# A graph message-passing kernel: the attribute split moved through two PSUM banks in halves, and one tile of seven prelude super rows fetched row by row by SyncE

## What was changed

The attribute split is cut from eight parts on VectorE into 16 halves that pass through PSUM. For each half ScalarE copies it to two PSUM banks (`eP`) and to the first bf16 piece, VectorE subtracts that piece in PSUM, ScalarE casts the rest to the second piece, and VectorE subtracts that one from PSUM into the third. The half is taken up with chunk q of tabB for 16 of the 25 chunks. The squares of the node layer, before a ScalarE Square for each chunk, become a `scalar_tensor_tensor` of VectorE. The supers 24, 32, ..., 72 lose their eighth gather: SyncE loads the 128 indices and issues 128 copies of one row of 384 bytes into the ring slot, 16 rows after each of the eight spills from super f - 8 to f - 1. SyncE now waits for the end of the tabA stores ahead of the spills from super 13 on. The rest renames turn semaphores and writes the sizes of the row fetch in the loop as tables with the same values.

```diff
+PRE = tuple(range(24, 80, 8))
+NQH = 16
+        def half_at(q):
+            return next((h for h in range(NQH) if h * QB // NQH == q), None)
+        HC = XC // 2
+        eP = ps[:, 4:6, :].rearrange("p b n -> p (b n)")[:, 0:HC]
+        def half(h, g=None):
+            b = h // 2 % 2
+            rows = part[b] if g is None else piece[b][g]
+            return rows[:, (h % 2) * HC:(h % 2 + 1) * HC]
 # SyncE
             def spill_super(s):
-                sp.wait_ge(gathered[s % 2], (s // 2 + 1) * (16 * TS))
+                sp.wait_ge(gathered[s % 2], (s // 2 + 1) * (16 * TS) - 16 * sum(f <= s and f % 2 == s % 2 for f in PRE))
+                if in_prelude(s):
+                    sp.wait_ge(prow_in, 16 * P * (PRE.index(s) + 1))
                 sp.dma_start(spill[s:s + 1, :, :].rearrange("o p n -> (o p) n"), G[:, s % RS, :])\
                     .then_inc(spilled[s % RS], 16)
 ...
-                for q in range(3 * k, 3 * k + 3):
+                for q in range((2 * k - 1) * QB // NQH + 1 if k else 0, (2 * k + 1) * QB // NQH + 1):
                     store_b(q)
-                sp.wait_ge(split_done, k + 1)
+                sp.wait_ge(split_done, 2 * k + 2)
 ...
+            def prelude_fetch(f, part):
+                if part == 0:
+                    with nc.allow_non_contiguous_dma(reason="indices of single rows"):
+                        sp.dma_start(pidx[0:1, :], srcT[:, f * TS + TS - 1:f * TS + TS].rearrange("p o -> o p"))\
+                            .then_inc(pidx_in, 16)
+                    sp.wait_ge(spilled[f % RS], 16 * (f // RS))
+                    sp.wait_ge(pidx_in, 16 * (PRE.index(f) + 1))
+                    sp.sem_inc(passed, 1)
+                for j in (16 * part, 16 * part + 8):
+                    _, values = nc.values_load_multi_w_load_instructions(
+                        pidx[0:1, j:j + 8], engines=[mybir.EngineType.SP], min_val=0, max_val=NP,
+                        skip_runtime_bounds_check_because="src holds numbers of nodes")
+                    for m in range(8):
+                        sp.dma_start(G[j + m:j + m + 1, f % RS, (TS - 1) * C:TS * C], tabA[bass.ds(values[m], 1), :])\
+                            .then_inc(prow_in, 16)
+
+            for b in range(4):
+                sp.wait_ge(a_out[b], 16 * (QT + (b == 0)))
             for s in range(EARLY[-1][-1] + 1, NE):
                 spill_super(s)
+                for f in PRE:
+                    if 0 <= s - (f - 8) < 8:
+                        prelude_fetch(f, s - (f - 8))
 # GpSimd
             def gather(s, table):
-                for t in range(TS - 2 * (s in fetched)):
+                for t in range(TS - FT * (s in fetched) - in_prelude(s)):
 # ScalarE, for chunk q, e = half_at(q)
-                act.wait_ge(nrel_done, q + 1)
-                act.activation(ps[0:C, 6 + b, :], chunk, ACT.Square, accum_out=nsQ[:, q:q + 1]).then_inc(nsq_done, 1)
+                if e is not None:
+                    k = e // 2
+                    act.wait_ge(part_in[k % 2], 16 * (k // 2 + 1))
+                    if k >= 2:
+                        act.wait_ge(piece_out[k % 2], 48 * (k // 2))
+                    if e:
+                        act.wait_ge(split_done, e)
+                    act.activation(eP, half(e), ACT.Copy).then_inc(e_p0, 1)
+                    act.activation(half(e, 0), half(e), ACT.Copy).then_inc(e_p0, 1)
                 act.wait_ge(b_r1, q + 1)
                 act.activation(bbS[:, q % 3, :, 1, :], rows_b, ACT.Copy).then_inc(b_p2, 1)
+                if e is not None:
+                    act.wait_ge(e_r1, e + 1)
+                    act.activation(half(e, 1), eP, ACT.Copy).then_inc(e_p1, 1)
 # VectorE
-            for k in range(XP):
-                b = k % 2
-                ...
-                step(dve.tensor_copy(piece[b][0], part[b]))
-                ...
-                step(dve.tensor_tensor(part[b], part[b], piece[b][0], ALU.subtract))
-                ...
-                step(dve.tensor_copy(piece[b][1], part[b]))
-                ...
-                step(dve.tensor_tensor(piece[b][2], part[b], piece[b][1], ALU.subtract), split_done)
+            for q in range(QB):
+                e = half_at(q)
+                b_first(q)
+                dve.wait_ge(nrel_done, q + 1)
+                at = ps[0:C, 6 + q % 2, :]
+                dve.scalar_tensor_tensor(out=at, in0=at, scalar=0.0, in1=room[0:C, q * NQ:(q + 1) * NQ],
+                                         op0=ALU.max, op1=ALU.mult, accum_out=nsQ[:, q:q + 1]).then_inc(nsq_done, 1)
+                if e is not None:
+                    dve.wait_ge(e_p0, 2 * e + 2)
+                    step(dve.tensor_tensor(eP, eP, half(e, 0), ALU.subtract), e_r1)
+                b_last(q)
+                if e is not None:
+                    dve.wait_ge(e_p1, e + 1)
+                    step(dve.tensor_tensor(half(e, 2), eP, half(e, 1), ALU.subtract), split_done)
```

More of the change, by code:

```diff
@@ L25 @@
 RAW = 8
+PRE = tuple(range(24, 80, 8))
 FETCHED = PER - 1
-FROM, ROWS = 3, 8
+FT = 2
+ROW_SPLIT = (0, 64, P)
+FROM = (3, 0)
+ROWS = ((8, 8, 8, 8, 8, 8, 8, 8, 8, 8, 8, 8, 8, 8, 8, 8),
+        (8, 8, 8, 8, 8, 8, 8, 8, 8, 8, 8, 8, 8, 8, 8, 8))
+NQH = 16
 EARLY = ((0, 1), (2, 3), (4,), (5, 6), (7,), (8, 9), (10,), (11, 12))
@@ L64, in gnn_kernel @@
     HX = C1 + W
+    assert all(sum(ROWS[e]) == (ROW_SPLIT[e + 1] - ROW_SPLIT[e]) * FT for e in range(2))
     assert C == 96 and ED == 4 and EP == (NS + 1) * SE and NL * LC <= EP and NE % RS == 0 and NS == PER * NIT + 3
@@ L91, in gnn_kernel @@
         Gs = sb("Gs", [P, TS * C])
-        GX = sb("GX", [P, 2, C])
-        ridx = [sb(f"ridx{e}", [1, P], I32) for e in range(2)]
+        pidx = sb("pidx", [1, P], I32)
+        GX = sb("GX", [P, FT, C])
+        ridx = [sb(f"ridx{e}", [1, (ROW_SPLIT[e + 1] - ROW_SPLIT[e]) * FT], I32) for e in range(2)]
         NDR = -(-(NS + 1) // P)
@@ L234, in gnn_kernel @@
         split_done = sem("split_done")
+        e_p0 = sem("e_p0")
+        e_r1 = sem("e_r1")
+        e_p1 = sem("e_p1")
         st_pe = sem("st_pe")
@@ L243, in gnn_kernel @@
         stage_set = sem("stage_set")
-        pool_turn = sem("pool_turn")
-        dve_turn = sem("dve_turn")
-        act_turn = sem("act_turn")
         z_done = sem("z_done")
@@ L258, in gnn_kernel @@
         rows_in = [sem(f"rows_in{e}") for e in range(2)]
-        rows_turn = [sem(f"rows_turn{e}") for e in range(2)]
+        pidx_in = sem("pidx_in")
+        prow_in = sem("prow_in")
+        passed = sem("passed")
         xt_copied = sem("xt_copied")
@@ L320, in ring_step, with in_prelude @@
             return u - sum(u > v for v in SPILLED)
+        def in_prelude(s):
+            return s in PRE
         def is_fetched(s):
@@ L326, in load_rows_idx @@
         def load_rows_idx(eng, e, i):
[L328 to L331, removed]
+            with nc.allow_non_contiguous_dma(reason="indices of single rows"):
+                eng.dma_start(ridx[e][0:1, :].rearrange("o (p t) -> o p t", t=FT),
+                              srcT[ROW_SPLIT[e]:ROW_SPLIT[e + 1], bass.ds(super_at(i, FETCHED) * TS + TS - FT, FT)]
+                              .unsqueeze(0)).then_inc(ridx_in[e], 16)
         def fetch_rows(eng, e, kind, i, u):
-            if not FROM <= u < FROM + 16:
+            if not FROM[e] <= u < FROM[e] + len(ROWS[e]):
                 return
-            j = (u - FROM) * ROWS
+            j, n = sum(ROWS[e][:u - FROM[e]]), ROWS[e][u - FROM[e]]
             if j == 0:
@@ L340, in fetch_rows @@
                 eng.wait_ge(hpre_done, PER * i + 3)
-                eng.sem_inc(rows_turn[e], 1)
+                eng.sem_inc(passed, 1)
             _, values = nc.values_load_multi_w_load_instructions(
-                ridx[e][0:1, j:j + ROWS], engines=[kind], min_val=0, max_val=NP,
+                ridx[e][0:1, j:j + n], engines=[kind], min_val=0, max_val=NP,
                 skip_runtime_bounds_check_because="src holds numbers of nodes")
-            for m in range(ROWS):
-                p = 64 * e + (j + m) // 2
-                eng.dma_start(GX[p:p + 1, m % 2, :], tabA[bass.ds(values[m], 1), :]).then_inc(rows_in[e], 16)
+            for m in range(n):
+                p = ROW_SPLIT[e] + (j + m) // FT
+                eng.dma_start(GX[p:p + 1, (j + m) % FT, :], tabA[bass.ds(values[m], 1), :]).then_inc(rows_in[e], 16)
         def turn_at(i, u):
@@ L435, in _ @@
                     load_part(k + 2)
-            for q in range(3 * XP, QB):
+            for q in range((NQH - 1) * QB // NQH + 1, QB):
                 store_b(q)
@@ L551, in gathered_at @@
             def gathered_at(s):
-                return 16 * TS * (s // 2) - 32 * sum(f < s and f % 2 == s % 2 for f in fetched)
+                return 16 * TS * (s // 2) - 16 * sum(f < s and f % 2 == s % 2 for f in PRE) - 16 * FT * sum(f < s and f % 2 == s % 2 for f in fetched)
             def gather(s, table):
-                for t in range(TS - 2 * (s in fetched)):
```

(66 more changed lines are left out.)

## The program it belongs to

```python
node_feat = mlp(x, W_node, ...)                       # 12500 x 96
edge_feat = mlp(edge_attr, W_edge, ...)               # 412500 x 96
message = mlp(concat([x[src], x[dst], edge_feat], 1), W_msg, ...)
agg = segment_sum(message, dst, num_segments=12500)
out = layernorm(x + agg + node_feat)                  # over the 96 channels
```

## Baseline

| what | value |
|---|---|
| time, median of 3 runs | 4115.29 us (4112.45 to 4117.23) |
| the profiled execution: time, span | 4116.55 us, 4114.7 us |
| GpSimd busy | 3063.4 us (74% of the span) |
| TensorE matmuls busy | 3223.6 us (78%) |
| VectorE, ScalarE busy | 1800.1 us (44%), 1267.8 us (31%) |
| DMA | 444.56 MB, mean 108 GB/s |
| chain that ended last, by engine | GpSimd 71%, issue 25%, all others 1% or less each |
| 3120 gathers of tabA rows by GpSimd | 2966.6 us busy, 951 ns each, idle before them 978.8 us, of it "issue" 976.7 us |
| gathers of x rows (64) | 61.9 us busy, 967 ns each |

### Its profile

The page is one execution under the profiler, slowest core; times in us unless marked ns, Lnnn a source line. Parts: engine busy times, 40 slices in busy tenths (PEclk is TensorE's granted clock), DMA queues, the critical chain, the costliest instruction groups (busy, mean ns, idle before and its releaser), DMA issues.

```text
span 4114.7 us, 77251 instructions
## 1 busy us (share of the span) xinstructions
PE 3223.6 (78%) x18852; PEld 2722.2 (66%) x18852; DVE 1800.1 (44%) x3347; ACT 1267.8 (31%) x1876; POOL 3063.4 (74%) x3244
## 2 busy tenths in 40 slices
PE   6778888258888888887788887778788788887877
PEld 5452222057787787777777777777777777777776
DVE  3669999323343333333333333333333333333335
ACT  0428898212222222222222222222222222222224
POOL 7777777777777777777777777777777777777774
PEclk9999999998887777887878878887877878778776
DMA  7755555333444444444434444443443444434342
GB/s 219 262 179 140 140 142 142 95 92 89 96 99 95 97 94 93 97 93 96 96 91 97 93 97 96 93 99 89 97 95 93 95 92 98 95 92 99 92 96 63
DMA packets 294061, 444.56 MB, mean 108 GB/s; under 512 B 136994, under 2 KB 146524, under 8 KB 289268
## 3 DMA queue, kind: packets, MB, share of 16 engines
q1 hardware_dynamic: 179005, 250.02, 20.9%
q0 software_dynamic: 101888, 156.70, 19.4%
q10 hardware_dynamic: 12652, 32.64, 3.2%
HBM read 379.74 MB, written 59.30 MB: 107 GB/s over the span
## 4 chain that ended last, share of the span: by engine, by line
POOL 71%; issue 25%; PE 1%; SPq 1%; DMA 1%; DVE 1%; ACT 0%; POOLq 0%; DVEq 0%; ACTq 0%
POOL G L557 71%; PE ps L783 1%; SPq L373 1%; PE ps L941 0%; DMA tabA<-Hpre 0%; DMA G<-tabA,idx_all 0%; POOL G L606 0%; POOLq L575 0%; DVE bst L1283 0%; DVE mv L1274 0%; PE ps L874 0%; SPq L369 0%; ACT G L734 0%; ACT HXb L739 0%; DVE sd L1269 0%
## 5 line engine op out<-in xcount | busy, mean ns | idle before, releaser
L557 POOL DMA_INDIRECT G<-tabA,idx_all x3120 | 2966.6, 951 | 978.8 <-issue 976.7
L863 PEld LDWEIGHTS ps<-w3p,rO 97*128 97x128 f32 x6448 | 1232.9, 232 | 74.6 <-issue 22.7
L863 PE MATMUL ps<-w3p,rO 97*128 97x96 f32 x6448 | 1267.3, 335 | 0.0
L874 PE MATMUL ps<-HXb 128*97 128x137 f32 x6448 | 1119.7, 341 | 186.0 <-DVE gacc L1142 173.6
L874 PEld LDWEIGHTS ps<-HXb 128*97 128x97 f32 x6448 | 1032.4, 210 | 214.0 <-DVE gacc L1142 199.1
L1116 DVE TENSOR_TENSOR Hpre<-ps,G 128x768 f32<-128x768 f32 x303 | 290.2, 958 | 1421.6 <-DMA G<-tabA,idx_all 1232.8
L676 ACT ACTIVATE rO<-ps 96x1024 f32<-96x1024 f32 x404 | 411.6, 1019 | 1207.4 <-issue 899.8
L866 PE MATMUL ps<-Bw,rO 120*128 120x96 bf16 x3224 | 744.5, 231 | 0.0
L683 ACT ACTIVATE HXb<-Hpre 128x768 f32<-128x768 f32 x403 | 341.4, 847 | 1296.7 <-DVE Hpre L1116 1099.7
L847 PE MATMUL ps<-eaS,weS 96*96 96x512 bf16 x808 | 288.9, 443 | 512.8 <-DMA eaS<-pieces 304.8
L1103 DVE TENSOR_TENSOR rO<-dlB,ps 120x1024 bf16<-120x1024 bf16 x404 | 491.2, 1216 | 176.8 <-DMA dlB<-dloc_rows 175.6
(11 more groups left out here) (133 smaller groups left out, 1039.8 us busy)
## 6 DMA issues: line engine op xcount, KB each, us to landing
dlB<-dloc_rows SPq DMA_DIRECT2D x404, 240.0 KB
G<-tabA,idx_all POOLq DMA_INDIRECT x3120
GX<-tabA SPq DMA_DIRECT2D x2560, 0.4 KB
GX<-tabA ACTq DMA_DIRECT2D x2560, 0.4 KB
spill<-G SPq DMA_DIRECT2D x80, 384.0 KB, 3.7
Gs<-spill SPq DMA_DIRECT2D x80, 384.0 KB
room<-pieces ACTq DMA_DIRECT2D x101, 288.0 KB
eaS<-pieces SPq DMA_DIRECT2D x404, 72.0 KB
```

The lines of the kernel that those rows point to most:

```text
L557: pool.indirect_dma_start(G[:, s % RS, t * C:(t + 1) * C], None, table, bass.IndirectOffsetOnAxis(ap=idx_all[:, s * TS + t:s * TS + t + 1] ...
L863: pe.matmul(o, rE[:, b, t * P:(t + 1) * P], w3p[:, :], start=True, stop=False)
L874: last = pe.matmul(ps[0:C1, 6 + b, 0:HX], HXb[:, b, t, 0:C1], HXb[:, b, t, :], start=(t == 0), stop=(t == TS - 1))
```

## Timing with the edit

The edit saved 0.86% of the run time.

| | before | after |
|---|---|---|
| time, median | 4113.87 us (4 runs) | 4078.49 us (4 runs, 4077.14 to 4080.13) |
| ratio, 95% interval | | 0.9914 [0.9896, 0.9931] |
| span of the profiled execution | 4114.7 us | 4076.2 us |
| end of the last gather | 4034.15 us | 3994.87 us |

The kernel is 35.4 us faster (38.5 us between the two profiled executions). The time came from GpSimd ahead of the loop. This is the page after: the engines' busy time, the chain by engine, and the group of gathers (busy, mean ns; idle before them and what ended it).

The account below looks back on a forecast made before the run. The prediction took the kernel as bound by GpSimd's gathers from the prelude to the last super. Gains of 23 us (stretch) and 9 us (seven gathers) sum to 32 us; with 2 us kept back it expected 4085 us, range 4078 to 4102 us.

Parts of the forecast that it names:

- 23 us for gathers no longer stretched: Attribute split, 90 to 210 us: 75 gathers at 1.241 us each fall to 0.938 us, giving 75 x 0.303 = 23 us.
- 2 us kept back: Whole kernel: 2 us held back from the 32 us sum for residual stretching and new waits.
- both operands lie in SBUF: Attribute split: such VectorE work stretches a gather beside it, 2.22 us against 0.94 us beside a subtract with a PSUM operand.
- Room in the other prelude work: Prelude outside GpSimd: about 90 us of room, as VectorE sat idle 94.69 us before the loop's first work.
- SyncE near balance: Supers with row copies: SyncE needs some 9.5 us each, GpSimd 10.2 us; the ring's ten slots cover a lag.
- The slow way: SyncE needs 12 us for each of 56 supers, falls 100 us behind, GpSimd waits for slots: 4135 us; slower 0.05.
- seven gathers go: 9 us: GpSimd in the prelude: seven gathers removed, each 300/236 = 1.27 us with its gap, give 9 us.

## Review

### Why the prediction was right, and one term short

The forecast was 4085 us (range 4078 to 4102), from 23 us for gathers no longer stretched, 9 us for seven gathers gone, and 2 us kept back. Measured were 4078.49 us, 35.4 us below before. That is 0.5 us inside the lower end of the range, and that it still lies inside is luck: the range was not drawn for the stalls described below.

**The main cause** is the one forecast. GpSimd's gathers set the pace from the prelude to the last super, and beside VectorE's subtracts with both inputs in SBUF, and beside its casts from SBUF to SBUF, a gather is stretched. Before, the 128 x 1616 f32 subtracts and casts of the attribute split did this: a gather took up to 2.93 us in place of 0.94. With the split moved through PSUM and every gather kept, the kernel took 4093.81 us, 21.9 us less than before, and the gathers between 90 and 210 us went from 1.241 us each to 0.94 us. That the operand's home does it, and neither DMA traffic nor VectorE's time, is shown by 60 extra subtracts of 0.95 us in a stage free of the split: with all operands in SBUF they cost 22.3 us (4100.80 us), with one of them in PSUM nothing (4077.65 us). The forecast's wording, that both operands lie in SBUF, fits the subtracts; a reduction of 3.52 us from one tile of SBUF into another left its gathers at 0.94 us.

The Trainium skill's page "SBUF — State Buffer", section "SBUF: two separate sides", describes a port pair that VectorE and GpSimd share as an exclusive lock. By the page VectorE takes it in its two-port modes, and GpSimd can't write the descriptors of its DMAs meanwhile; with two SBUF inputs VectorE takes it only against a GpSimd operation that reads SBUF. A gather reads its indices from SBUF (`idx_all`), and the traces agree as to the subtracts: in the kernel before, one ended at 124.89 us, and the gather that had begun at 123.50 us needed another 0.83 us from there, as if it had then done nearly all its work. Which of a gather's accesses waits, the reading of indices or the writing of descriptors, no run here tells apart. The page lets such a lock hold for the whole instruction of whoever began first; in the kernel before, a cast that began 0.10 us after a gather still stretched it from 0.94 to 1.22 us, and the measurement decides.

**Room in the other prelude work**: forecast at about 90 us, and right. VectorE idled 75.19 us before the loop where it had been 94.69 us. With the 60 extra subtracts that have an operand in PSUM the loop's first work on VectorE began at 835.38 in place of 819.08 us, after 32.18 us of idling, and the time stayed.

**SyncE near balance**: the forecast gave SyncE, which now issues 16 row copies with each spill, 9.5 us for a super, and GpSimd 10.2 us. It was 10.36 us (16 copies alone took 7.3 us in place of the 6.3 us forecast) against GpSimd's 9.95 us, so the balance tipped the other way. SyncE's spills lagged 38 us behind the gathers at super 17 and 61 us at super 71, and the ring of ten slots hid it. The slow way, GpSimd waiting for slots, did not come about: leaving SyncE's row copies out gained no more than 1.0 us (4077.47 against 4078.49 us).

**The term that was mis-sized** is "seven gathers go: 9 us". With their 0.30 us gaps they are 7 x 1.25 = 8.7 us, but taking them away was worth 15.3 us with the new split and 16.1 us with the old one. The other 7 us lie in stalls, which the forecast had only spread evenly over all gathers, in its mean of 1.27 us. Once in about fourteen supers GpSimd stops for 1 to 6 us before a single gather, with nothing to wait for. Up to 1.1 ms there are seven of these in each of the three kernels with all eight gathers (before: 22.3 us in all; new split alone: 25.8; with SyncE's row copies going to a spare tile: 22.8), always after gathers 113, 225, 337, 449, 561, 673 and 785. In the five kernels with seven gathers fewer there are five to seven, of 12.0 to 15.1 us in all (15.0 in the changed one). Each sum is of one profiled execution. Leaving out the gathers did this with no row copies at all (14.5 us, 4077.47 us), and the row copies without leaving out gathers did not (4092.69 us).

The account between the two profiled executions, by the end of the last gather (39.3 us earlier): 23.0 us of stretch, 8.7 us for the seven gathers with their gaps, 7.3 us of stalls between 60 and 1100 us, and about 0.3 us of all else.

What stays open is what the stalls are and why they shorten. They come at the same places of GpSimd's program and not at the same times: before and with the new split alone the third falls at 459 and at 438 us, both times after gather 337. In the kernels with seven gathers fewer they stand after gathers 113, 225, 336, 446, 557, 667 and 778, as far as they occur, which is again every 14 supers. That points to GpSimd's own program rather than to other engines; no kernel here was made to test it. The loading of that program is a rival that the traces don't decide: a DMA packet of the kind "instruction" fell in two of the seven stalls of the kernel before, and in five none.

### What to carry to other kernels

Where GpSimd issues the DMAs that set the pace, look in the timeline for the gathers that take longer than their median and at what VectorE runs beside them: giving a subtract with two SBUF inputs a PSUM operand, by a ScalarE copy if need be, was worth the whole stretch here (21.9 us) and can be elsewhere, as long as ScalarE and VectorE have time to spare. Taking an operation off the engine that sets the pace can be worth more than its mean time with its share of the idle time: here that mean gave 9 us and the kernel gained 15. Look for rare long gaps in that engine's timeline, and put them into the range. When a second engine takes over such work, compare its time for a step with that of the first and count the slots between them; a small deficit costs nothing as long as the slots last.

### What the runs showed of the hardware

- A gather's loss depends on where in it the VectorE operation falls. A subtract of 0.95 us that began 0.45 us before a gather cost it 0.37 us, and the gather in whose last 0.14 us the same subtract began lost nothing (0.94 us). In all 60 cases the stretched gather ended 0.81 to 0.83 us after the subtract. Hence 0.37 us for each of the 60 and not the 0.55 us scaled from the old subtracts.
- VectorE operations that read or write SBUF with one operand in PSUM run beside gathers without a trace in either (0.94 us for both).
- Being in SBUF with all operands is not enough: a reduction of 128 x 3232 bf16 into one column (3.52 us) left the gathers beside it at 0.94 us, where a cast from SBUF to SBUF of 1.00 us stretched one to 1.22 us.
- 896 row copies of 384 bytes issued by SyncE within some 580 us had no effect on the gathers running beside them: 0.94 us each, with and without.
- GpSimd's stalls of 1 to 6 us come, where they occur, at the same places of its program in all these kernels, 14 supers apart, and seven gathers fewer, of some 785 up to there, shortened their sum by a third to a half.
